# A graph attention layer with mixed experts: the set-up stage's x loads, store buffers, small loads and expert weights are reordered

### What is the reference?

```python
def gnn(feat, dist, W, w_att_src, w_att_dst, src, dst):        # feat: 6250 x 256, 4 heads of 64
    ft = (feat @ W).reshape(n, H, OUT)
    e_src = jnp.sum(ft * w_att_src, axis=-1, keepdims=True)
    e_dst = jnp.sum(ft * w_att_dst, axis=-1, keepdims=True)
    e = leaky_relu(e_src[src] + e_dst[dst], 0.2)
    ex = jnp.exp(e - segment_max(e, dst)[dst])
    a = ex / segment_sum(ex, dst)[dst] * dist
    return segment_sum(ft[src] * a, dst).reshape(n, H * OUT)

def ffn(x, Wr, br, W1, b1, ..., W2, b2, ..., Wo, bo):          # 8 experts of 256 x 256 x 256
    w = softmax(x @ Wr + br)
    h = relu(bn1(x @ W1[e] + b1[e]));  h = relu(bn2(h @ W2[e] + b2[e]))
    return sum over e of w[e] * (h @ Wo[e] + bo[e])

x = x + gnn(layernorm(x), ...)
x = x + ffn(layernorm(x), ...)
```

### What does the change do?

x comes in ten groups of at most four pairs. Five are issued at the start, and five between the table's stores (after those of pairs 0, 3, 6, 9 and 12). There are three store buffers and not two. The sixteen small parameter loads go to GpSimd's queue, ahead of the padded copies, which are now cut in 50 rows and not 125. The twelve loads of expert weights leave the set-up stage: SyncE issues them behind the windows of pairs 1 to 3 and the first residual loads, ahead of the target lists of pair 1. VectorE normalises pairs 0 and 1 before the attention products, and some 125-row transfers are cut in 112 and 13 rows.

```diff
-X_GROUPS = (0, 1, 2, 4, 8, 16, 25)
+X_GROUPS = (0, 1, 2, 4, 6, 9, 12, 15, 18, 21, 25)
+X_AFTER = {0: 5, 3: 6, 6: 7, 9: 8, 12: 9}
+FT = 3
...
         def _(sp):
-            load_x(sp, 0)
-            load_x(sp, 1)
-            load_x(sp, 2)
-            sp.dma_start(dst_all[0:NT, :], dst.rearrange("(a b) -> a b", a=NT)).then_inc(p_all, 16)
-            load_x(sp, 3)
+            for k in range(4):
+                load_x(sp, k)
+            for p0, p1 in ROWS_CUT:
+                sp.dma_start(dst_all[p0:p1, :], dst.rearrange("(a b) -> a b", a=NT)[p0:p1, :]).then_inc(p_all, 16)
             load_x(sp, 4)
-            ... (wr, br_all, bo_four, bn_rows: 16 loads, now in pool's program)
-            load_x(sp, 5)
             def store_rows(g):
                 sp.wait_ge(t_kept, g.n * 2 + 2)
                 for p0, p1 in ROWS_CUT:
-                    sp.dma_start(table_pairs[g.n, p0:p1], ft_rows[p0:p1, g.par, :, :]).then_inc(t_stored[g.par], 16)
+                    sp.dma_start(table_pairs[g.n, p0:p1], ft_rows[p0:p1, g.n % FT, :, :]).then_inc(t_stored[g.n % FT], 16)
+                if g.n in X_AFTER:
+                    load_x(sp, X_AFTER[g.n])
-            def store_and_load(g):
-                store_rows(g)
-                i, q = divmod(g.n - WEIGHTS_AT, 4)
-                if 0 <= i < 3:
-                    buf, dram = ((w1, W1), (w2, W2), (wo, Wo))[i]
-                    sp.dma_start(buf[:, q * 4:q * 4 + 4, :], ...).then_inc(weights_in, 16)
...
+            def load_weights():
+                for buf, dram in ((w1, W1), (w2, W2), (wo, Wo)):
+                    for q in range(4):
+                        sp.dma_start(buf[:, q * 4:q * 4 + 4, :], ...).then_inc(weights_in, 16)
...
             for n in range(1, WINS):
                 load_window(sp, Pair(n))
             load_res(Pair(0))
             load_res(Pair(1))
+            load_weights()
             def first(a):
                 load_dst_low(a + 1, 0)
                 load_dst_low(a + 1, 1)
...
         def _(pool):
+            pool.dma_start(wr[:], ...).then_inc(small_in, 16)      # and 15 more: br_all, bo_four, bn_rows
             pool.wait_ge(fills, 3)
-            pool.dma_start(dst_pad[1:1 + E].rearrange("(a b) -> a b", a=NT), ...).then_inc(pads_src, 16)
+            pool.dma_start(dst_pad[1:1 + E].rearrange("(a b) -> a b", a=TILES), ...).then_inc(pads_src, 16)
...
             def keep_rows(g):
                 act.wait_ge(t_ft, g.n * 2 + 2)
-                if not g.begins(2):
-                    act.wait_ge(t_stored[g.par], g.half * 32)
+                if not g.begins(FT):
+                    act.wait_ge(t_stored[g.n % FT], g.n // FT * 32)
...
             moments(Pair(0))
             moments(Pair(1))
+            norm(Pair(0))
+            norm(Pair(1))
             dve.wait_ge(attn_in, 48)
...
-            over_pairs(2, NP, normalise_and_plan)
+            moments(Pair(2))
+            moments(Pair(3))
+            aside(3)
+            over_pairs(4, NP, normalise_and_plan)
```

More of the change, by code:

```diff
@@ L33 @@
 LOW_AT = 12
-WEIGHTS_AT = 4
 NORMS = 4
@@ L261, in gnn_ffn_kernel @@
         t_kept = sem("t_kept")
-        t_stored = [sem("t_stored0"), sem("t_stored1")]
+        t_stored = [sem(f"t_stored{i}") for i in range(FT)]
         p_all, p_in, p_first, p_coarse, p_block, p_fetched, p_row, p_flag, p_ready = (
@@ L348, in area @@
             return setup[:, taken - size:taken]
-        ft_rows = area(4 * ROW).rearrange("p (r u c) -> p r u c", r=2, u=2)
+        ft_rows = area(FT * 2 * ROW).rearrange("p (r u c) -> p r u c", r=FT, u=2)
         dst_all, dst_prev, blk = (area(EB).bitcast(I32) for _ in range(3))
-        scr, scr2 = area(EB), area(EB)
+        scr = area(EB)
         dst_and, dst_bf = prep[:, 0:EB].bitcast(I32), prep[:, EB:EB + EB // 2].bitcast(BF16)
@@ L408, in _ @@
         def _(sp):
-            load_x(sp, 0)
-            load_x(sp, 1)
-            load_x(sp, 2)
-            sp.dma_start(dst_all[0:NT, :], dst.rearrange("(a b) -> a b", a=NT)).then_inc(p_all, 16)
-            load_x(sp, 3)
-            load_x(sp, 4)
[L416 to L422, removed]
-            load_x(sp, 5)
+            for k in range(4):
+                load_x(sp, k)
+            for p0, p1 in ROWS_CUT:
+                sp.dma_start(dst_all[p0:p1, :], dst.rearrange("(a b) -> a b", a=NT)[p0:p1, :]).then_inc(p_all, 16)
+            load_x(sp, 4)
             def store_rows(g):
@@ L427, in store_rows @@
                 for p0, p1 in ROWS_CUT:
-                    sp.dma_start(table_pairs[g.n, p0:p1], ft_rows[p0:p1, g.par, :, :]).then_inc(t_stored[g.par], 16)
-            def store_and_load(g):
-                store_rows(g)
-                i, q = divmod(g.n - WEIGHTS_AT, 4)
-                if 0 <= i < 3:
-                    buf, dram = ((w1, W1), (w2, W2), (wo, Wo))[i]
-                    sp.dma_start(buf[:, q * 4:q * 4 + 4, :], dram.rearrange("e (c k) n -> k (e c) n", k=P)[:, q * 4:q * 4 + 4, :]
-                                 ).then_inc(weights_in, 16)
-            over_pairs(0, LOW_AT, store_and_load)
+                    sp.dma_start(table_pairs[g.n, p0:p1], ft_rows[p0:p1, g.n % FT, :, :]).then_inc(t_stored[g.n % FT], 16)
+                if g.n in X_AFTER:
+                    load_x(sp, X_AFTER[g.n])
+            over_pairs(0, LOW_AT, store_rows)
             sp.wait_ge(low_ready, 1)
-            sp.dma_start(dst_low[0:E].rearrange("(a b) -> a b", a=NT), dst_bf[0:NT, :]).then_inc(low_stored, 16)
+            for p0, p1 in ROWS_CUT:
+                sp.dma_start(dst_low[0:E].rearrange("(a b) -> a b", a=NT)[p0:p1, :], dst_bf[p0:p1, :]).then_inc(low_stored, 16)
             sp.dma_start(dst_low[E:E + WIN].rearrange("(a b) -> a b", a=P), pad_low[:, :]).then_inc(low_stored, 16)
-            over_pairs(LOW_AT, NP, store_and_load)
+            over_pairs(LOW_AT, NP, store_rows)
+            def load_weights():
+                for buf, dram in ((w1, W1), (w2, W2), (wo, Wo)):
+                    for q in range(4):
+                        sp.dma_start(buf[:, q * 4:q * 4 + 4, :], dram.rearrange("e (c k) n -> k (e c) n", k=P)[:, q * 4:q * 4 + 4, :]
+                                     ).then_inc(weights_in, 16)
             def all_stored(eng):
-                eng.wait_ge(t_stored[0], 32 * ((NP + 1) // 2))
-                eng.wait_ge(t_stored[1], 32 * (NP // 2))
+                for r in range(FT):
+                    eng.wait_ge(t_stored[r], 32 * len(range(r, NP, FT)))
             def path():
                 all_stored(sp)
-                sp.wait_ge(low_stored, 32)
+                sp.wait_ge(low_stored, 48)
                 sp.nop().then_inc(table_ready, 1)
@@ L529, in _ @@
             pool.iota(bo_i, [[EX, 2]], base=0, channel_multiplier=1).then_inc(consts, 1)
+            pool.dma_start(wr[:], Wr.rearrange("(c k) e -> k c e", k=P)).then_inc(small_in, 16)
+            pool.dma_start(br_all[:], br.rearrange("(a e) -> a e", a=1).broadcast_to([P, EX])).then_inc(small_in, 16)
+            for i in range(4):
+                pool.dma_start(bo_four[i * EX:(i + 1) * EX, :], bo).then_inc(small_in, 16)
+            for l, params in enumerate(((b1, g1, be1, m1, v1), (b2, g2, be2, m2, v2))):
+                for i, prm in enumerate(params):
+                    pool.dma_start(bn_rows[16 * i:16 * i + 16, l, :], prm.rearrange("e (c k) -> (e c) k", k=P)).then_inc(small_in, 16)
             pool.wait_ge(fills, 3)
[L532 to L535, removed]
+            pool.dma_start(dst_pad[1:1 + E].rearrange("(a b) -> a b", a=TILES), dst.rearrange("(a b) -> a b", a=TILES)).then_inc(pads_src, 16)
+            pool.dma_start(src_pad[0:E].rearrange("(a b) -> a b", a=TILES), src.rearrange("(a b) -> a b", a=TILES)).then_inc(pads_src, 16)
+            pool.dma_start(dist_pad[0:E].rearrange("(a b) -> a b", a=TILES),
+                         dist.rearrange("(a b) c d -> a (b c d)", a=TILES)).then_inc(pads_src, 16)
             pool.dma_start(src_pad[E:E + WIN].rearrange("(a b) -> a b", a=P), pad_fill[:, 0:TE]).then_inc(pads_src, 16)
@@ L540, in _ @@
             pool.wait_ge(pads_src, 16 * 7)
-            pool.dma_start(dst_prev[0:NT, :], dst_pad[0:E].rearrange("(a b) -> a b", a=NT)).then_inc(p_in, 16)
+            for p0, p1 in ROWS_CUT:
+                pool.dma_start(dst_prev[p0:p1, :], dst_pad[0:E].rearrange("(a b) -> a b", a=NT)[p0:p1, :]).then_inc(p_in, 16)
             pool.wait_ge(p_block, 1)
@@ L576, in _ @@
             load_window(pool, Pair(0))
-            pool.wait_ge(low_stored, 32)
+            pool.wait_ge(low_stored, 48)
             for u in range(2):
                 load_low(pool, Pair(0), u)
-            pool.wait_ge(t_stored[0], 32 * ((NP + 1) // 2))
-            pool.wait_ge(t_stored[1], 32 * (NP // 2))
+            for r in range(FT):
+                pool.wait_ge(t_stored[r], 32 * len(range(r, NP, FT)))
             def released(events):
@@ L925, in keep_rows @@
                 act.wait_ge(t_ft, g.n * 2 + 2)
-                if not g.begins(2):
```

(13 more changed lines are left out.)

### What did one profiled run look like?

The page is one execution under the profiler, slowest core; times in us unless marked ns, Lnnn a source line. Parts: engine busy times, 40 slices in busy tenths (PEclk is TensorE's granted clock), DMA queues, the critical chain, the costliest instruction groups (busy, mean ns, idle before and its releaser), DMA issues.

```text
span 1620.1 us, 23895 instructions
## 1 busy us (share of the span) xinstructions
PE 1492.8 (92%) x8358; PEld 1298.6 (80%) x8358; DVE 1184.3 (73%) x2195; ACT 749.2 (46%) x1341; POOL 1015.4 (63%) x934
## 2 busy tenths in 40 slices
PE   3670689999999999999999999999999999999998
PEld 2450577878888888888888888888888888888887
DVE  4660654578877887888788788878877887888751
ACT  1340133245555545545545555555455555545553
POOL 1027657767777777777777777777777777777000
PEclk9885799999999999999999999999999999999999
DMA  7765434434344434443443444343344434343000
GB/s 189 218 194 149 128 93 120 125 112 117 108 125 117 127 104 131 110 125 110 115 125 106 126 116 131 100 129 113 109 126 115 128 103 128 111 128 89 10 3 11
DMA packets 106161, 187.49 MB, mean 116 GB/s; under 512 B 38479, under 2 KB 70596, under 8 KB 106011
## 3 DMA queue, kind: packets, MB, share of 16 engines
q0 software_dynamic: 44144, 123.00, 27.6%
q1 hardware_dynamic: 61337, 62.42, 13.3%
q10 hardware_dynamic: 560, 0.52, 0.2%
HBM read 172.72 MB, written 14.42 MB: 116 GB/s over the span
## 4 chain that ended last, share of the span: by engine, by line
PE 70%; DVE 11%; issue 7%; ACT 4%; DMA 3%; SPq 3%; POOL 2%; ACTq 0%; DVEq 0%
PE bankH L786 35%; PE bankY L815 17%; PE bankE L745 5%; PE bankE L746 5%; PE bankE L738 3%; DMA table<-gath 3%; ACT msg_hi L967 3%; POOL gath L637 2%; DVE onehot L1345 2%; SPq L386 2%; PE bankB L723 1%; DVE x L1459 1%; DVE stats L1408 1%; DVE x L1406 1%; DVE x L1402 1%
## 5 line engine op out<-in xcount | busy, mean ns | idle before, releaser
L637 POOL DMA_INDIRECT gath<-table,src_win x900 | 1003.5, 1115 | 399.3 <-issue 224.6
L995 ACT ACTIVATE h<-bankH,bn_shift,bn_scale 128x250 f32<-128x250 f32 x800 | 401.7, 553 | 482.9 <-PE bankH L786 478.0
L786 PE MATMUL bankH<-h,w 128*128 128x250 f32 x1600 | 448.1, 399 | 0.0
L786 PE MATMUL bankH<-xT,w 128*128 128x250 f32 x1600 | 378.5, 379 | 1.6 <-ACT xT L981 1.4
L815 PE MATMUL bankY<-wo,h 128*125 128x256 f32 x1600 | 378.1, 379 | 1.1 <-DVE x L1459 1.1
L815 PEld LDWEIGHTS bankY<-wo,h 128*125 128x125 f32 x1600 | 296.2, 188 | 42.4 <-issue 1.4
L786 PEld LDWEIGHTS bankH<-xT,w 128*128 128x128 f32 x1600 | 296.9, 192 | 33.7 <-ACT xT L981 1.1
L1390 DVE TENSOR_TENSOR msg_lo<-gath,msg_hi 128x2340 fp32r<-128x2340 f32 x88 | 228.4, 2595 | 95.7 <-ACT msg_hi L967 95.7
L786 PEld LDWEIGHTS bankH<-h,w 128*128 128x128 f32 x1600 | 279.6, 199 | 18.1
L1459 DVE SCALAR_TENSOR_TENSOR x<-bankY,gate,x 125x256 f32<-125x256 f32 x400 | 174.0, 476 | 154.0 <-PE bankY L815 153.8
L967 ACT ACTIVATE msg_hi<-gath 128x2340 fp32r<-128x2340 f32 x88 | 189.2, 2150 | 190.7 <-PE bankE L746 190.7
(11 more groups left out here) (181 smaller groups left out, 972.9 us busy)
## 6 DMA issues: line engine op xcount, KB each, us to landing
onehot_t<-dst_low SPq DMA_DIRECT2D x48, 576.0 KB, 5.2
gath<-table,src_win POOLq DMA_INDIRECT x900, 2.8
x_res<-in_x SPq DMA_DIRECT2D x25, 250.0 KB
out<-x SPq DMA_DIRECT2D x25, 250.0 KB
table<-gath SPq DMA_DIRECT2D x25, 227.5 KB
w<-in_L_ffn_W SPq DMA_DIRECT2D x8, 512.0 KB, 5.5
wo<-in_L_ffn_Wo SPq DMA_DIRECT2D x4, 512.0 KB, 6.1
gath<-in_x SPq DMA_DIRECT2D x1, 2016.0 KB
```

Source lines behind the costliest of these rows:

```text
L637: pool.indirect_dma_start(gath[:, g.slot(u), t, :], None, table, bass.IndirectOffsetOnAxis(src_win[:, g.win, u, t:t + 1], 0)).then_inc(row ...
L786: mm = pe.matmul(target[:, hc * 2 * NT:(hc + 1) * 2 * NT], weights[:, e * KC + c, hc * P:(hc + 1) * P], operand(c), start=(c == 0), stop=( ...
L995: ins = act.activation(target[:, e % 2, hc, :, :].rearrange("p u n -> p (u n)"), source[:, hc * 2 * NT:(hc + 1) * 2 * NT], ACT.Relu, bias= ...
```

### What were the times without the change?

| what | value |
|---|---|
| median of three runs | 1619.68 us (1618.13 to 1620.72) |
| profiled execution, its own time | 1621.68 us |
| its span in the profile | 1620.1 us |
| mean granted TensorE clock | 0.968 |
| busy: PE, PEld, DVE, ACT, POOL | 92%, 80%, 73%, 46%, 63% |
| DMA queue q1 (SyncE's loads and stores) | 62.42 MB, 13.3% of 16 engines' span |
| DMA queue q0 (GpSimd's, the gathers above all) | 123.00 MB, 27.6% |
| chain that ended last, by engine | PE 70%, DVE 11%, issue 7%, ACT 4%, DMA 3%, SPq 3%, POOL 2% |

### Did it help?

The edit saved 1.5% of the run time.

The changed kernel takes 1596.58 us (median of four runs, 1595.96 to 1597.87) against 1620.2 us (1618.13 to 1623.79). The ratio is 0.9852, with a 95% interval of 0.9839 to 0.9865: 1.5% faster. The profiled execution took 1596.23 us, with a span of 1594.6 us.

What follows compares the result with a forecast made beforehand. The prediction put the set-up stage, whose last store the first gather awaits, on the path, with the main stage bound by TensorE and untouched: 1619.7 - 28 - 4 + 2 + 8 = 1597.7; it predicted 1597 us, range 1586 to 1609.

Steps and rivals of the forecast that it cites:

- 2.4 us a pair, so minus 28: Set-up stage's copies of table rows: 2.4 us a pair, so 58 us and not 86, minus 28 us.
- First rows 4 us earlier, as pair 1's x is no longer crowded: Set-up start: small groups and target copies no longer crowd pair 1's x, first table rows some 4 us earlier.
- Padded copies later, plus 2: GpSimd's sixteen small loads delay the padded copies some 9 us; VectorE may wait at pair 10: plus 2 us.
- Weights beside the gathers, 8 us given back: Weights run beside the gathers, pair 1's target lists queue behind them; delay beyond VectorE's slack put at 8 us.
- weights of 35 to 42 us: Time the weights take beside the gathers at 150 to 180 GB/s, by which pair 1's target lists come later.
- slack of 22: VectorE's wait for pair 1's target lists ended at 136.91, its next need was at 162.32: some 22 us spare.
- Slower if held back by over 34 us: Kernel ends slower, some 1625 us, if weights hold gathers and lists back by over 34 us; chance of slower 0.04.
- the early stall: Set-up stage: copy at 51.83 us idle 16.33 us for a store queued behind x, with only two buffers.
- one price for three parts together: Moving big x loads, a third buffer and taking 6.3 MB of weights out were priced jointly at minus 28 us.

### Why was the prediction right?

**The main cause.** The time fell from 1620.2 to 1596.6 us because the set-up stage that builds the table in DRAM, which the first gather waits for, ended sooner: the first gather starts at 86.6 us and not at 115.0. It ended sooner because ScalarE's copies hardly wait for a store any more (5.3 us in 2 waits against 32.4 in 13). Of the 27.9 us by which the last copy is earlier, 15.6 lie ahead of pair 2's copy, where the one long wait for a store had been, 7.0 ahead of pair 1's, where VectorE had stood 6.57 us for x of later pairs, 4.3 ahead of pair 0's, and 1.1 behind pair 2. The x order alone did not bring it, and with any of four parts missing some of it is lost. Four runs undid one part of the change each; the fifth added one part alone to the kernel before:

| what is missing | first gather, us | later than 86.6 by | time, us |
|---|---|---|---|
| x in groups between the stores | 101.1 | 14.6 | 1610.8 |
| weights out of the set-up stage | 101.7 | 15.2 | 1605.6 |
| third store buffer | 95.8 | 9.2 | 1608.5 |
| small loads on GpSimd's queue | 89.7 | 3.1 | 1598.9 |
| all but the x order (that alone added to the kernel before) | 115.5 | 28.9 | 1615.8 |

The first four add up to some 42 us, and the whole change brought 28.4. Three of them serve one thing: a store must land before its buffer is wanted again. With all of x ahead of the stores, 20.9 us of waits for stores were there; with the weights between them, 25.5; with two buffers, 20.7. With the x order alone the stall of 16.3 us went, and 29.2 us of shorter waits for stores stood in for it. The small loads act otherwise: with them back on SyncE's queue the waits for stores are 6.6 us, and the loss is in the first copy. The late weights, the third buffer and GpSimd's small loads were never tried alone, so what each would bring by itself is not known.

By the Trainium skill, "DMA: Bandwidth & Descriptors", section "Queues, rings and completion order", the descriptors of an issuing engine are taken on each DMA engine in the order of its ring. The trace with all of x issued up front agrees: SyncE's first store stood behind x and was issued at 35.17 us and not at 21.37, and a copy waited 19.25 us for its buffer.

**"2.4 us a pair, so minus 28".** The cause was right and the size 4.3 us too large: from the first copy to the last it took 62.3 us, 2.6 a pair, so 23.7 us fewer than the 86.0 of before. The 2.4 was an estimate between the 2.1 of the last pairs and the 3.6 of the mean, and no row gave it. Two things kept the pairs above it: 5.3 us of waits for stores, and 7.2 us between pair 3 and pair 4, around which VectorE waits 2.4 us for the fifth x group and then 3.2 us for TensorE's part of the plan (the place where each tile's edges begin).

**"First rows 4 us earlier, as pair 1's x is no longer crowded".** It was 4.3, and VectorE had pair 1's x at 8.24 us and not at 11.98. But the earlier x was not enough by itself: with the x order alone VectorE had it at 8.98, and the first copy came at 24.76 against 24.89. There VectorE multiplies W with the attention vectors before it normalises pairs 0 and 1, and stood 2.74 us for these vectors. So the 4 us also need something of the rest of the change. Moving the small loads back to SyncE's queue, and with it the padded copies to the front of GpSimd's, cost 2.4 of them; the new order on VectorE and the new cuts of the copies were not undone alone, and their share stays open.

**"Padded copies later, plus 2".** The delay came and the cost did not: GpSimd issued them 8.3 us later (10.8 against 2.5 us), but VectorE's step of pair 10 that reads them ran at 36.4 us without a wait.

**"Weights beside the gathers, 8 us given back".** The mechanism was right and the size nearly twice too large: 4.6 us. The 8 does not follow from the prediction's own numbers either: weights of 35 to 42 us against a slack of 22 would give 13 to 20. Counted from the first gather, the second half of the lists was there 27.2 us later than before (51.21 against 24.06), 4.7 more than the slack of 22.45. The sum had the target lists alone in it, and named slower gathers only as part of what could make the kernel slower. The gathers' last row came 2.8 us later: the last one landed 5.9 us from its issue against 2.8, and with the weights back in the set-up stage the stretch from the first gather to the last gathered row was 47.2 us again and not 49.8. So the lists cost 1.8 us on top of that, and with them issued ahead of the weights those 1.8 us were back and the 2.8 stayed.

**"Slower if held back by over 34 us".** The sum's own set-up gain is 28 + 4 - 2 = 30 us, so a delay of 30 would have been enough to lose it. The delay was 4.6.

**Where it was luck.** The forecast of the whole lies within 1.1 us of the time (1597.7 against 1596.6), closer than its terms are. The set-up gain was put 4.3 us too large, and against it stand 2 us for padded copies that cost nothing and 3.4 too many for the weights. Had the three errors not had opposite signs, the forecast would have missed by up to 10 us, still inside its range of 1586 to 1609. And the prediction laid the loss to the early stall and gave one price for three parts together. Curing that stall by the x order alone left the first gather at 115.5 us and the time at 1615.8; only the parts together brought the 28.

### What carries over to other kernels?

A stall at one place in a stage whose queue is full further on need not be worth its length: ask what the next waits would be with it gone, and look at all waits for the same releaser over the stage. Their sum is not a gain either, since work catches up behind a wait: read the gain from the time of the last piece. Stores that free a buffer should stand in their queue ahead of loads that are wanted only later, with a buffer more than the pace seems to need. Bulk loads moved out of a stage go to the next one: put what that stage waits for first in the queue ahead of them.

### What did the runs show of the hardware that was not expected?

GpSimd's issue of gathers did not slow down when the DMA engines went from 0.47 to 1.01 busy: 36 were issued over 43.9 us, and over 44.2 in the kernel before. Only the landing got slower, by 3.1 us. So 36 gathers in a row lost that once and not 36 times. The Trainium skill, "DMA: Bandwidth & Descriptors", section "Queues, rings and completion order", says that each DMA engine takes turns between its queues, packet by packet. The traces agree in so far as the gathers were not shut out by 6.3 MB of weights in the other queue: the last landed in 5.9 us.

The main stage's time varied by 3.7 us between profiled runs with the same code in it: from pair 0's scans to the end it was 1457.8 us in the kernel before, 1456.1 in the changed kernel and 1454.1 with the x order alone. The granted clock in the windows of 200 to 300 and of 300 to 500 us was 0.96 and 0.98, 1.00 and 0.99, and 0.98 and 0.99, so it does not order them by itself, and the cause stays open. A change of under 4 us in this kernel is better read from a point in the trace, here the start of pair 0's scans, than from the whole time.
